# mLSTM stage: gates on 128 rows, values turned on chip, maxima moved buffer to buffer, norm and additions inside an unrolled loop

**Trace summary.** How to read it: one execution, slowest core, us unless ns; L and a number is a source line. 1 busy time by engine, 2 the same in 40 slices (tenths; PEclk the granted TensorE clock), 3 DMA queues, 4 the chain that set the end, 5 groups by cost and what they waited for, 6 DMA issues and landing times. The chain is left out here.

```text
span 1434.5 us, 30490 instructions
## 1 busy us (share of the span) xinstructions
PE 1093.2 (76%) x8571; PEld 854.1 (60%) x8571; DVE 907.5 (63%) x2670; ACT 604.0 (42%) x1165; POOL 781.7 (54%) x883
## 2 busy tenths in 40 slices
PE   4439835993689889286758999997999985798892
PEld 2429733782478778263435655554778742688782
DVE  5563354567767677788875743336899824676765
ACT  2127526442446555154312333225555552365551
POOL 7226755565246776554445888864444210467763
PEclk9659967997889999697988999998999987699996
DMA  4052127000421121304023555532000004212115
GB/s 122 3 183 50 49 80 125 1 0 0 160 69 48 54 54 46 133 1 122 1 65 74 100 110 111 111 55 63 1 0 0 0 8 153 68 49 53 54 44 193
DMA packets 85657, 93.70 MB, mean 65 GB/s; under 512 B 18037, under 2 KB 65142, under 8 KB 85014
## 3 DMA queue, kind: packets, MB, share of 16 engines
q1 hardware_dynamic: 61158, 54.56, 13.2%
q0 software_dynamic: 21504, 30.08, 10.2%
q10 hardware_dynamic: 2864, 7.50, 1.4%
HBM read 64.28 MB, written 27.82 MB: 64 GB/s over the span
## 5 line engine op out<-in xcount | busy, mean ns | idle before, releaser
L1285 PE MATMUL psum<-f_xsT,f_w1e 128*128 128x128 f32 x1448 | 205.4, 286 | 5.8 <-ACT f_xsT L1336 2.0
L1246 POOL DMA_INDIRECT d_y<-f_y,f_dst x160 | 157.6, 985 | 82.2 <-DVE f_y L1423 47.4
L1293 PE MATMUL psum<-f_w,f_hT 128*128 x1448 | 197.2, 280 | 0.6 <-DVE f_y L1423 0.5
L1285 PEld LDWEIGHTS psum<-f_xsT,f_w1e 128*128 128x128 f32 x1448 | 181.9, 197 | 19.4 <-issue 9.9
L1293 PEld LDWEIGHTS psum<-f_w,f_hT 128*128 128x128 f32 x1448 | 179.3, 195 | 2.6 <-issue 1.2
L1242 POOL DMA_INDIRECT f_xs<-d_xn,f_src x128 | 123.9, 968 | 96.4 <-POOLq L983 53.9
L627 PE MATMUL psum<-ident,xn 128*128 128x128 f32 x256 | 49.9, 375 | 123.3 <-DVE xn L592 121.9
L1349 ACT ACTIVATE f_hT<-f_hpre 128x512 f32<-128x512 f32 x142 | 89.5, 630 | 90.7 <-DVE f_hpre L1383 89.9
L627 PEld LDWEIGHTS psum<-ident,xn 128*128 128x128 f32 x256 | 42.9, 196 | 130.4 <-ACT xn L597 122.7
L2651 POOL DMA_INDIRECT d_acc<-f_y,f_token x64 | 101.6, 1588 | 33.4 <-issue 17.4
L1339 ACT COPY f_w1e<-f_w 128x512 f32 x181 | 111.8, 618 | 15.1 <-issue 5.9
(11 more groups left out here) (477 smaller groups left out, 2433.1 us busy)
## 6 DMA issues: line engine op xcount, KB each, us to landing
f_w<-d_y SPq DMA_DIRECT2D x16, 512.0 KB, 6.9
d_xn<-xn ACTq DMA_DIRECT2D x3, 2080.0 KB, 11.8
f_w<-in_L_ffn_W SPq DMA_DIRECT2D x2, 2048.0 KB
a_v<-in_ctx SPq DMA_DIRECT2D x4, 1024.0 KB, 12.1
f_wg<-in_WgT SPq DMA_DIRECT2D x16, 256.0 KB, 2.8
f_wu<-in_WuT SPq DMA_DIRECT2D x16, 256.0 KB, 3.3
f_wd<-in_WdT SPq DMA_DIRECT2D x16, 256.0 KB, 4.2
d_y<-f_y,f_dst POOLq DMA_INDIRECT x160, 2.3
```

The lines of the kernel that those rows point to most:

```text
L1246: nc.gpsimd.indirect_dma_start(k.d_y, bass.IndirectOffsetOnAxis(m.dst[:, t:t + 1], 0), y[:, t % RY, :], None).then_inc(scattered[t % RY], 16)
L1285: last = nc.tensor.matmul(BH[n % 2][:, s * P:(s + 1) * P], w1e[:, u, s * P:(s + 1) * P], xsT[:, u, :], start=True, stop=True)
L1293: last = nc.tensor.matmul(BY[n % 2][:, 0:D], hT[:, n % RT, s, :], m.w2[:, bass.ds(e + s * D, D)], start=s == 0, stop=s == HS - 1)
```

**Starting point.**

| | before |
|---|---|
| time, median of 3 (lowest to highest) | 1436.37 us (1435.67 to 1436.41) |
| own time of the profiled execution: its span | 1434.5 us |
| mLSTM stage in it | 219.0 to 359.0 us |
| of that, first to last multiply of the turns | 253.0 to 334.4 us |
| granted TensorE clock, share of full speed: 233.4 to 246.7, 246.7 to 253, 253 to 336, 336 to 359 us | 0.76, 0.63, 1.00, 0.59 |
| busy in 253 to 336 us: PE, DVE, ACT, POOL | 81.3, 49.5, 36.4, 53.2 us |

**Computes.**

```python
gate_in = jnp.concatenate([q, k, v], axis=-1)          # k = v = ctx_1024
pre = gate_in @ ifgate_w.T + ifgate_b
pre = 15.0 * jnp.tanh(pre / 15.0)
i_pre, f_pre = pre[..., :NH].transpose(0, 2, 1), pre[..., NH:].transpose(0, 2, 1)
lf_cs = jnp.cumsum(jax.nn.log_sigmoid(f_pre), axis=-1)
log_d = lf_cs[..., :, None] - lf_cs[..., None, :] + i_pre[..., None, :]   # masked to s <= t
m = jnp.max(log_d, axis=-1, keepdims=True)
s_mat = (qh @ kh.T / 4) * jnp.exp(log_d - m)
denom = jnp.maximum(jnp.abs(jnp.sum(s_mat, axis=-1, keepdims=True)), jnp.exp(-m)) + 5e-05
h = s_mat @ vh / denom
h = h * jax.lax.rsqrt(jnp.mean(h * h, axis=-1, keepdims=True) + 1e-6) * (1.0 + outnorm_w)
x = x + h
```

**Patch.** The gate weights are padded with 24 zero columns on either side, so that four slices of them place four blocks of tokens in the 8-row groups of a quarter: all 128 partitions are in use, with 256 columns. The maxima go from one on-chip buffer to another. Values are products of the context and an identity, copied out by ScalarE (even heads) and VectorE (odd). The turns are written out in Python, not in a hardware loop, with decay ahead of the weighted sum; norm, scaling, additions and statistics run in parts of eight tiles inside them, with the inverse root as exp(-0.5 ln).

```diff
-        self.w, self.bias = self.sb("w", [P, 2, 3, 32]), self.sb("bias", [P, 2])
+        self.w, self.bias = self.sb("w", [P, 2, 3, NE + 2 * self.PAD]), self.sb("bias", [P, 2])
...
-            for c in range(4):
-                sp.dma_start(self.bias[c * 32:c * 32 + 8, q:q + 1], rows).then_inc(self.loaded, 16)
+            sp.dma_start(self.bias[:, q:q + 1], bass.AP(bias.tensor, bias.offset + q * 8, [[0, P // 8], [1, 8], [1, 1]])).then_inc(self.loaded, 16)
...
-        hout = v2[:, 0:NT * VB].rearrange("p (j h w) -> p j h w", j=NT, w=HW)
+        hout_at = sb("hout", [P, NT * VB])
...
+            for x in range(4):
+                at = 2 * x + p
+                eng.dma_start(mrow[at:at + 1].rearrange("o m (g t) -> o (m g) t", t=S), top[p:P:2, x * S:(x + 1) * S]).then_inc(m_in, 16)
+        def copy_values(copy, h, c, done):
+            half, bs = slice(h * S, (h + 1) * S), slice(c * VC, (c + 1) * VC)
+            copy(vb[half, bs, :, h * HW:h * HW + DH],
+                 k.bank[VALUE_BANK[c]][half].rearrange("s (b g d) -> s b g d", b=VC, d=DH)).then_inc(done, 1)
...
             def _(sp):
-                sp.wait_ge(top_done, 2)
-                for c in range(4):
-                    sp.dma_start(d_m[:, c * ROW:(c + 1) * ROW], top[c * W:c * W + NH].rearrange("h r f -> h (r f)")).then_inc(stored, 16)
-                sp.wait_ge(stored, 64)
+                sp.wait_ge(top_done, 1)
                 sp.wait_ge(rows_zeroed, 1)
                 load_maxima(sp, 0)
...
             def _(pool):
-                g.memset(mrow[0:S], 0.0).then_inc(rows_zeroed, 1)
...
+                def add_heads(j):
+                    pool.wait_ge(scaled, 2 * (j // PART) + j % PART // 4 + 1)
+                    g.tensor_tensor(k.x[:, j, :], hg[:, j].rearrange("p h d -> p (h d)"), k.x[:, j, :], ALU.add).then_inc(x_added, 1)
+                for m in range(NT):
...
+                    if m >= 2 * PART:
+                        add_heads(m - 2 * PART)
...
-                    g.tensor_tensor(xs, hg[:, js].rearrange("p j h d -> p (j h d)"), xs, ALU.add).then_inc(x_added, 1)
+                for j in range(NT - 2 * PART, NT - 4):
+                    add_heads(j)
...
             def _(pe):
+                def values(c):
+                    for i in range(VC):
+                        at = (c * VC + i) * S
+                        for h in range(2):
+                            last = nc.tensor.matmul(k.bank[VALUE_BANK[c]][h * S:(h + 1) * S, i * S:(i + 1) * S], k.ctxT[:, at:at + S],
+                                                    k.ident[:].rearrange("d (g t w) -> d t g w", t=2, w=DH)[:, h], start=True, stop=True)
+                    last.then_inc(v_turned, 1)
...
+                for m in range(NT):
+                    u = m % 2
+                    if m < NT - 1:
+                        scores(m + 1, 1 - u)
+                    if m < NT - 2:
+                        decay(m + 2, u)
+                    weigh(m, u)
...
             def _(act):
-                for n in (0, 2, 1, 3):
-                    spread_values(n, nc.scalar.copy)
-                act.wait_ge(stored, 64)
+                act.wait_ge(top_done, 1)
                 act.wait_ge(rows_zeroed, 1)
                 load_maxima(act, 1)
...
+                for c in range(VC):
+                    act.wait_ge(v_turned, c + 1)
+                    copy_values(nc.scalar.copy, 0, c, v_even)
...
+                    if m % PART == 5 and m > PART:
+                        inverse_roots(m // PART - 1)
+                inverse_roots(PARTS - 1)
+                k.load_root_table()
...
             def _(dve):
+                nc.vector.memset(mrow[0:S], 0.0).then_inc(rows_zeroed, 1)
...
+                for m in range(NT):
+                    u = m % 2
+                    if m >= 4:
                         square_sum(m - 4, u)
                     multiply(m, u)
+                    if m < NT - 1:
                         shift(m + 1, 1 - u)
+                    c = m // PART - 1
+                    if c >= 0 and m % PART == 4:
+                        denominators(c)
+                    if c >= 0 and m % PART == 6:
+                        refine(c)
+                    if c >= 0 and m % PART == 7:
+                        scale(c, 0)
+                    if c >= 1 and m % PART == 0:
+                        scale(c - 1, 1)
+                    if m > 2 * PART:
+                        measure(m - 2 * PART - 1)
...
+                c = PARTS - 1
+                denominators(c)
+                scale(c - 1, 1)
+                for j in range(NT - 2 * PART - 1, NT - 2 * PART + 4):
+                    measure(j)
+                refine(c)
+                scale(c, 0)
+                scale(c, 1)
+                last = slice(NT - 4, NT)
+                xs = flat(k.x[:, last, :])
+                dve.wait_ge(scaled, 2 * PARTS)
+                step(TT(xs, hg[:, last].rearrange("p j h d -> p (j h d)"), xs, ALU.add))
+                for j in range(NT - 4, NT):
+                    tile_stats(k, j)
+                for j in range(NT - 2 * PART + 4, NT - 4):
+                    measure(j)
```

More of the change, by code:

```diff
@@ L1568, in mlstm @@
     VB = G * VW
-    ROW = T // 4
-    HALF = ROW // 2
+    CW = T * NH // P
+    SEQS = CW // S
+    PADW = weights.PAD
+    PART, PARTS = 8, NT // 8
+    VC = 8
     with ExitStack() as st:
@@ L1577, in mlstm @@
         TT, TS, STT = nc.vector.tensor_tensor, nc.vector.tensor_scalar, nc.vector.scalar_tensor_tensor
-        w, bias, gain, v2 = weights.w, weights.bias, weights.gain, weights.v2
+        w, bias, gain = weights.w, weights.bias, weights.gain
         wl = weights.loaded
@@ L1581, in mlstm @@
         vb = vbuf[:, 0:B * VB].rearrange("s (b g w) -> s b g w", g=G, w=VW)
-        rows4 = sb("rows", [P, 4, 2, HALF])
-        pre_i, pre_f, lfc, top = [rows4[:, n] for n in range(4)]
-        keep, cut = sb("keep", [P, HALF]), sb("cut", [P, HALF])
+        rows = sb("rows", [P, NT * D])
+        pre_i, pre_f, lfc, top = [rows[:, n * CW:(n + 1) * CW] for n in range(4)]
+        hg = rows[:].rearrange("p (j h d) -> p j h d", j=NT, d=DH)
+        keep, cut = sb("keep", [P, CW]), sb("cut", [P, CW])
         mrow = sb("mrow", [P, NT // 2, G * S])
-        d_m = k.scratch("d_m", [NH, T])
         a_b = sb("a_b", [P, B, G])
@@ L1611, in mlstm, with first @@
         rows_zeroed, parity_sum, negated, warm = sem("rows_zeroed"), sem("parities_summed"), sem("identity_copied"), sem("tanh_table_loaded")
[L1612 to L1628, removed]
+        steps, den_ready, logged, rooted, scaled = [sem(s) for s in ("norm_steps", "denominators_made", "logged", "rooted", "scaled")]
+        def first(m):
+            return m % PART == 0 and m >= PART
         S_BANKS = k.psum[:, 0:4 * CH].rearrange("p (g f) -> p g f", g=4)[:, :, 0:6 * S].rearrange("p g (b x) -> p g b x", b=2)[:, :, :, 0:S]
         E_BANKS = k.psum[:, 4 * CH:6 * CH].rearrange("p (b f) -> p b f", b=2)[:, :, 0:G * S]
+        GATE_BANK = {1: 0, 0: 1}
+        VALUE_BANK = (2, 3, 4, 5, 0, 1, 2, 3)
         def pv_bank(u):
@@ L1634, in load_maxima, with part @@
         def load_maxima(eng, p):
[L1635 to L1645, removed]
+            for x in range(4):
[5 more added lines that the diff above has]
+                 k.bank[VALUE_BANK[c]][half].rearrange("s (b g d) -> s b g d", b=VC, d=DH)).then_inc(done, 1)
+        def part(c):
+            return slice(c * PART, (c + 1) * PART)
         with nc.Block() as block:
@@ L1708, in _ @@
                 pe.wait_ge(w_ready, 1)
                 for q in (1, 0):
-                    for i, src in enumerate((k.xnT, k.ctxT)):
-                        for r in range(2):
+                    for i, src in enumerate((k.ctxT, k.xnT)):
+                        for n in range(K4):
                             for c in range(4):
[L1713 to L1717, removed]
@@ L1718, in _ @@
-                pe.wait_ge(a_done, 2)
-                for n in range(16):
-                    block_n = pre_i.rearrange("q r f -> q (r f)")[:, n * S:(n + 1) * S]
+                                at = (K4 * c + n) * CW
+                                last = nc.tensor.matmul(k.bank[GATE_BANK[q]][c * W:(c + 1) * W, 0:CW],
+                                                        w[:, q, 1 - i, PADW - 8 * n:PADW - 8 * n + W], src[:, at:at + CW],
+                                                        start=i == 0 and n == 0, stop=i == 1 and n == K4 - 1)
@@ L1721, in _ @@
+                    last.then_inc(gates[q], 1)
+                for c in range(4):
+                    values(c)
+                pe.wait_ge(a_done, 1)
+                for n in range(SEQS):
                     for h in range(2):
-                        last = nc.tensor.matmul(k.bank[4 + n // 4][h * S:(h + 1) * S, (n % 4) * P:(n % 4 + 1) * P], block_n, k.ident[:],
+                        last = nc.tensor.matmul(k.bank[6][h * S:(h + 1) * S, n * P:(n + 1) * P], pre_i[:, n * S:(n + 1) * S], k.ident[:],
@@ L1723, in _ @@
```

(149 more changed lines are left out.)

131 lines of the change are left out of this document (52 added, 79 removed).

**Effect.** Run time went down by 1.6%.

| | before | after |
|---|---|---|
| median of 4 (lowest to highest), us | 1436.02 (1434.95 to 1436.41) | 1413.13 (1406.78 to 1416.30) |
| ratio, 95% interval | | 0.9841 (0.9814 to 0.9869) |
| span of the profiled execution, us | 1434.5 | 1414.1 |
| start of the stage's layer norm to first multiply, us | 44.40 | 31.49 |
| first to last multiply (31 turns), us | 80.70 | 83.74 |

The stage runs from the start of its layer norm to the start of the next; multiply is VectorE's product of scores and decay, one in each turn, and evacuation is ScalarE's copy of a turn's result. The stage gave 22.4 us.

A forecast was written before the change was run, and what follows sets the result against it. Three stretches of the mLSTM stage each had their own limit: setup, a loop bound by a two-turn chain, and a tail half GpSimd additions. -11 - 1 - 12 = -24 us took 1436.4 to 1412 us, range 1403 to 1422.

The forecast's parts named there:

- setup: Stretch of the mLSTM stage before the loop: predicted about -9 to -12 us, -11 taken.
- the turns: The stage's loop, 2.61 us a turn: predicted -1 us over 32 turns.
- the tail: From last evacuation to the next layer norm, 23.4 us: about 11.5 us left, predicted -12 us.
- the store: In setup, writing the maxima to DRAM: the change drops it and its 6.46 us.
- earlier maxima: In setup, one 256-column scan replaces two of 512, tanh now ahead of the logarithm: 3 us earlier in all.
- the values: In setup, TensorE products and 16 copies mostly fit beside the load; some 2 us taken back where they end last.
- a table cleared off GpSimd: In setup, the maxima table cleared off GpSimd: some gain, given no number.
- the chain over two turns: In the loop, decay, shift, exponential, multiply, then scores: decay ahead of the weighted sum shortens it about 1 us in two turns.
- a bare turn: In the loop, a turn of 2.61 us could take 2.3 to 2.4 us with the shorter chain.
- turns with norm work overflow: In the loop, VectorE's added denominators, scaling and statistics overflow its gap in three or four turns in eight.
- The feared other side: Loop's added VectorE and GpSimd work delays every turn over 0.8 us, ending near 1440 us; slower by over 0.2%: 0.04.

**Why the prediction was right, and which of its steps were not.**

The change was predicted to bring 24 us, in setup 11, in the turns 1 and in the tail 12, and the kernel took 1413.1 us where 1412 us was forecast. The trace shows 12.9, minus 3.0 and 12.5 us. The total is in part luck: the turns gave 4.0 us less than forecast, and setup and tail 2.4 us more. **The main cause is that work and transfers which stood alone before now run beside something else:** denominators and roots of three quarters of the tiles, scaling of 20 of the 32, additions of 16 and statistics of 15 lie under the turns (last evacuation to next layer norm 23.42 to 10.89 us), and the trip of the maxima to DRAM is gone, with four value transfers beside it (layer norm to first multiply 44.40 to 31.49 us).

Tail: the forecast was 11.5 us with one part of eight tiles and some twelve statistics left; it is 10.89 us, with seventeen statistics. That it is the overlap, and not cheaper operations, is shown: with the new operations put behind the last turn the tail took 24.43 us, and the stage 9.9 us more.

Setup: nearly the right size from partly wrong terms. The terms that were given a number, 6.46 us for the store and 3 us for earlier maxima, less 2 us for the values, add up to 7.5 us; the 11 us taken held 3.5 us more, for which only a table cleared off GpSimd was named.
- The store to DRAM was taken at 6.46 us, and those are gone. With the store alone put back it cost 2.89 us, and the stage 5.0 us. In the kernel before, the store's first packet began 4.10 us behind its issue, behind packets of the values; with the store alone put back it began 0.84 us behind. So about half of the 6.46 us was value traffic, which the prediction did not name.
- With the value transfers alone put back, into a buffer nobody reads, the first multiply came 5.2 us later. So either part, put back alone, costs about 5 us (the two need not add), and the prediction gave the value part a loss, 2 us for the products ending last. The products and the load end within 0.3 us of one another, at 239.04 and about 238.8 us, and cost nothing.
- The maxima were ready 2.1 us earlier, where 3 us were forecast (read from the two traces; no run puts the old layout of the gates back); the load took 6.16 us instead of 6.85 us, where no change was forecast.
- From first decay to first multiply 3.64 us went (6.25 to 2.61 us), of which the sum had nothing. About 1.0 us is the clock: in the kernel before, TensorE had run at granted clocks of 0.76 and 0.63, and its first decay took 2.05 us; now the value products keep it busy, the clock is at 1.00, and the decay takes 1.05 us. With the maxima sent through DRAM in the changed kernel it fell idle for 5.05 us, the clock to 0.50 (the lower of its two levels, 1.2 GHz), the decay took 2.05 us again, and the stretch 3.61 us. The other 2.6 us is an order of work, read from the two traces. In the kernel before, the first multiply stood behind a copy of the turned denominator terms, though the exponential that it needs had ended at 250.27 us:

```profile
249.64 0.63 ACT L1812 ACTIVATE a_v<-a_v 128x512 f32<-128x512 f32 x1 [5.72 <-DVE a_v L1866]
...
251.59 1.04 PE L1772 MATMUL psum<-ident,a_rows 128*128 128x128 f32 x8
252.67 0.42 DVE L1890 COPY a_em<-psum 128x256 f32<-128x256 f32 x1 [3.06 <-PE psum L1772]
253.01 0.68 DVE L1874 TENSOR_TENSOR a_v<-psum,a_v 128x512 f32<-128x512 f32 x1
```

  In the changed kernel the terms are turned ahead of the first decay.

The Trainium skill, in "DMA: Bandwidth & Descriptors", section "Issuing engines are not separate DMA queues", says that transfers issued by ScalarE, SyncE and GpSimd run on the same 16 DMA engines and interleave. With the value transfers put back the trace agrees: the values were issued by SyncE, and loads issued by SyncE and by ScalarE alike took 6.4 and 7.1 us to land (medians). The last load landed 5.9 us behind the end of its issue, and 3.2 us without the value transfers.

Turns: this is the step that failed. The prediction said that the chain over two turns sets the 2.61 us, that decay ahead of the weighted sum shortens it, and that a bare turn could take 2.3 to 2.4 us. A bare turn takes 2.61 us after as before, and with the old order put back it is 2.61 us still (83.41 us for 31 turns, against 83.74 us). With one of the two decay matmuls issued twice every bare turn grew to 3.04 us, by just the 0.43 us of that matmul: TensorE has no slack. The starts that the prediction read as a chain over two turns lie as far apart as they do when TensorE sets the pace; that is argued from the full engine and not tested by itself. TensorE's busy time, 81.3 of 83 us before the change, had said so.

The Trainium skill, in "Trainium Kernel Development and Optimization", section "Performance Expectations", holds that matmul busy time is a bad measure of how close a kernel is to its roofline, and that MFU (the share of the peak arithmetic rate) and the busy share of weight loads are good ones. In these turns the loads were busy 70.5 of 85.6 us (82%) and the matmuls 82.0 of 85.6 us (96%), and the added matmul showed that the engine was full. Whether an engine has slack is another question than its roofline; on that, here, the matmul row told more than the weight loads.

The second half of that step, that turns with norm work overflow, was right in direction, in five of the 31 distances between multiplies. A bare turn of 2.3 to 2.4 us would have given 6.5 to 9.6 us over 31 turns, so the 1 us taken left 5.5 to 8.6 us for the overflow. The turns cost 3.0 us more than before, and not for the amount of VectorE's work: VectorE waited 1.24 to 1.42 us for ScalarE's two small root operations, which stood behind an evacuation that waits for TensorE. With the two operations moved ahead of that evacuation the turns took 80.78 us, 0.3 us more than with no norm work in them, and the kernel 1406.55 us (0.9801 of the kernel before, 0.9774 to 0.9829); 3.3 of the 6.6 us by which it is faster than the changed kernel are the stage's.

The feared other side, 0.8 us more in every turn, did not come: GpSimd has 60.6 and VectorE 58.4 us of work in 85.6 us.

Left open: whether TensorE waited for instructions in its gaps beside the value traffic; what the new layout of the gates and the written-out loop are worth alone; and the scatter. The profiled rest of the program, unchanged, took from 1277.6 to 1286.0 us over eight kernels.

**What to carry to other kernels.**

When a period agrees both with a chain and with an engine's busy time, ask the engine first: add one instruction to it and see whether the period grows by all of it. Work put under a loop that another engine fills was nearly free here (0.3 us in the turns for 13.5 us in the tail), once nothing in it stood in an engine's queue behind an operation that waits for the full engine; the order of two small operations was worth 3 us here. A large transfer that ends well ahead of its use can still hold up small ones on the critical path: here it cost the store 3.3 us in the kernel before, and the last load 4.2 us when the value transfers were put back.

**What the runs showed of the hardware.**

- An idle TensorE costs after the gap as well: 5.05 us without work took the granted clock to 0.50 (1.2 GHz, the lower level), and the next four matmul records took 2.05 us instead of 1.05 us.
- Packets of a small transfer queue behind those of large ones: a store of 128 KB issued into 175 GB/s of 512 B packets had its first packet 4.10 us behind the issue, against 0.84 us without them.
- Beside four transfers of 1 MB (168 GB/s up to the maxima and 144 GB/s in the 8 us behind them) TensorE stood for 4.13 us and then, as they ended, for 1.31 us in the middle of independent products, with no semaphore event that released it; without them the row had only a wait for ScalarE's copy. The gaps ended 1.65 and 1.59 us behind 16 KB transfers of the instruction queue, the first of which came 5.7 us later than without the large transfers.
- The transfer of the maxima between on-chip buffers took about 5.7 us from the first issue to the last landing (233.09 to 238.8), and 6.3 us when its source was DRAM (234.20 to 240.5): the direct way saves the first trip, and little of the second.
